# Output products of pairs 0 to 3 with split operands, and new instruction lists, in attention gated by a feed-forward net

## The diff under test

The output products of pairs 0 to 3 are made of three products of split operands in place of one plain product. GpSimd splits the first four blocks of the output weights into the buffers of w1's split (WOS), once w1 has been read for the last time. DVE splits z of each of the four pairs (OS) into the buffers of the split weights `w_hi` and `w_lo`, once the weights that lay there have been read for the last time. The splits of weight chunks 2 and 3 move from ScalarE (high part) and DVE (rest) to GpSimd (WH, WS). The order in all five lists is new; on TensorE L.6 and O.0 now stand ahead of PV.6, S.7 is finished ahead of them, and LL.0 stands ahead of PV.7.0, LL.1 ahead of PV.7.5. Of the lists only the ends of TensorE's and DVE's and all of GpSimd's are shown.

```diff
     "pe": [
...
-        "PV.5.4 PV.5.5 S.7.0 S.7.1 S.7.2 PV.6.0 PV.6.1 PV.6.2 PV.6.3 PV.6.4 PV.6.5 L.5 L.6 S.7.3 S.7.4 S.7.5 PV.7.0",
-        "PV.7.1 PV.7.2 PV.7.3 PV.7.4 PV.7.5 LL.0 LL.1 O.0 O.1 O.2 O.3 O.4 O.5 O.6 LO.0 LO.1",
+        "PV.5.2 PV.5.3 PV.5.4 PV.5.5 S.7.0 S.7.1 S.7.2 S.7.3 S.7.4 S.7.5 L.6 O.0 PV.6.0 PV.6.1 PV.6.2 PV.6.3 PV.6.4",
+        "PV.6.5 LL.0 PV.7.0 PV.7.1 PV.7.2 PV.7.3 PV.7.4 LL.1 PV.7.5 O.1 O.2 O.3 O.4 O.5 O.6 LO.0 LO.1",
...
     "dve": [
...
-        "B.6.5 M.4.5 K.7.1 Q.7 RR.2 M.5.0 T.6 K.7.0 B.7.0 M.5.1 M.5.2 B.7.1 RR.3 M.5.3 B.7.2 M.5.4 B.7.3 M.5.5 M.6.0",
-        "B.7.4 M.6.1 RR.4 M.6.2 B.7.5 M.6.3 M.6.4 T.7 M.6.5 M.7.0 M.7.1 M.7.2 M.7.3 RR.5 RR.6 M.7.4 M.7.5 G LL.0 LZ.0",
-        "LL.1 LZ.1 LP LO.0 LO.1",
+        "B.6.5 K.7.0 RR.2 M.5.0 K.7.1 Q.7 M.5.1 T.6 M.5.2 B.7.0 M.5.3 M.5.4 M.5.5 B.7.1 B.7.2 M.6.0 M.6.1 B.7.3 M.6.2",
+        "B.7.4 M.6.3 RR.3 B.7.5 T.7 RR.4 M.6.4 OS.1 M.6.5 OS.2 M.7.0 M.7.1 M.7.2 RR.5 M.7.3 M.7.4 OS.3 M.7.5 RR.6 G",
+        "LL.0 LZ.0 LL.1 LZ.1 LP LO.0 LO.1",
     ],
     "pool": [
-        "NP.0 FH FL NP.1 W1S WS.0 WS.1 A.0.1 A.0.2 A.0.3 A.0.4 A.0.5 A.1.1 A.1.2 A.1.3 A.1.4 A.1.5 A.2.1 A.2.2 A.2.3",
-        "A.2.4 A.2.5 A.3.1 A.3.2 A.3.3 A.3.4 A.3.5 Z.0 A.4.1 A.4.2 A.4.3 A.4.4 A.4.5 Z.1 A.5.1 A.5.2 A.5.3 A.5.4 Z.2",
-        "A.5.5 A.6.1 A.6.2 Z.3 A.6.3 A.6.4 A.6.5 Z.4 A.7.1 A.7.2 A.7.3 Z.5 Z.6",
+        "NP.0 FH NP.1 FL W1S WS.0 WS.1 A.0.1 A.0.2 WOS WH.2 A.0.3 A.0.4 A.0.5 WS.2 A.1.1 A.1.2 WH.3 A.1.3 A.1.4 WS.3",
+        "A.1.5 A.2.1 A.2.2 Z.0 A.2.3 A.2.4 A.2.5 A.3.1 A.3.2 A.3.3 A.3.4 A.3.5 A.4.1 A.4.2 A.4.3 A.4.4 Z.1 A.4.5",
+        "A.5.1 A.5.2 A.5.3 A.5.4 A.5.5 Z.2 A.6.1 A.6.2 A.6.3 A.6.4 A.6.5 Z.3 A.7.1 A.7.2 A.7.3 Z.4 Z.5 Z.6",
     ],
...
+        SPLIT = 4
+        z_hi = [w_hi[:, :, :].rearrange("p r f -> p (r f)")[:, p * OWN:(p + 1) * OWN] for p in range(SPLIT)]
+        z_lo = [w_lo[:, :, :].rearrange("p r f -> p (r f)")[:, p * OWN:(p + 1) * OWN] for p in range(SPLIT)]
...
+                if e[0] == "WOS":
+                    for other in work:
+                        if reads(other, "w1") and other == last_reader["w1"]:
+                            pool.wait_ge(proj_full, use[other] + 1)
+                    pool.wait_ge(w1_lo_done, 1)
+                    pool.wait_ge(late_in, 32)
+                    wo_first = wo_sb[:, 0:SPLIT, :].rearrange("p n d -> p (n d)")
+                    nc.gpsimd.tensor_copy(w1_hi[:, :], wo_first).then_inc(wo_hi_done, 1)
+                    pool.wait_ge(wo_hi_done, 1)
+                    nc.gpsimd.tensor_tensor(w1_lo[:, :], wo_first, w1_hi[:, :].bitcast(F32), ALU.subtract)\
+                        .then_inc(wo_lo_done, 1)
+                if e[0] == "WH":
+                    pool.wait_ge(w_in[e[1]], 16)
+                    nc.gpsimd.tensor_copy(w_hi[:, e[1]], w_raw[:, e[1]]).then_inc(w_hi_done[e[1]], 1)
...
                     claim(e)
-                    pe.wait_ge(z_done, p + 1)
-                    if p < LAST - 1:
+                    if p < SPLIT:
+                        pe.wait_ge(wo_lo_done, 1)
+                        pe.wait_ge(z_split, p + 1)
+                    else:
+                        pe.wait_ge(z_done, p + 1)
+                    if p < SPLIT:
+                        cols = slice(p * P, (p + 1) * P)
+                        mm(end[:, 0, :], w1_hi[:, cols], z_hi[p], start=(p == 0), stop=False)
+                        mm(end[:, 0, :], w1_hi[:, cols], z_lo[p], start=False, stop=False)
+                        last = mm(end[:, 0, :], w1_lo[:, cols], z_hi[p], start=False, stop=False)
+                    elif p < LAST - 1:
                         last = mm(end[:, 0, :], wo_sb[:, p, :], z[:, p, :], start=(p == 0), stop=(p == LAST - 2))
...
-                if e[0] == "WS":
-                    split_w(e[1])
...
+                if e[0] == "OS":
+                    p = e[1]
+                    for other in work:
+                        for chunk in range((p * OWN) // (3 * CHUNK), ((p + 1) * OWN - 1) // (3 * CHUNK) + 1):
+                            if reads(other, chunk) and other == last_reader[chunk]:
+                                dve.wait_ge(proj_full, use[other] + 1)
+                    dve.wait_ge(z_done, p + 1)
+                    nc.vector.tensor_copy(z_hi[p], z[:, p, :]).then_inc(z_hi_done, 1)
+                    dve.wait_ge(z_hi_done, p + 1)
+                    nc.vector.tensor_tensor(z_lo[p], z[:, p, :], z_hi[p].bitcast(F32), ALU.subtract)\
+                        .then_inc(z_split, 1)
```

More of the change, by code:

```diff
@@ L46 @@
     "pe": [
[12 rows of a table removed]
[12 rows of a table added]
     ],
     "act": [
[7 rows of a table removed]
[7 rows of a table added]
     ],
     "dve": [
[9 rows of a table removed]
[9 rows of a table added]
     ],
     "pool": [
[3 rows of a table removed]
[3 rows of a table added]
     ],
     "sp": [
-        "RA.0 RB.0 RA.1 RC.0 RB.1 RA.2 RC.1 RA.3 RB.2 RB.3 RC.2 RA.4 RC.3 RB.4 RC.4 RA.5 RA.6 RB.5 RC.5 RB.6 RC.6",
+        "RA.0 RB.0 RA.1 RC.0 RB.1 RA.2 RC.1 RB.2 RA.3 RC.2 RB.3 RA.4 RC.3 RB.4 RA.5 RC.4 RB.5 RA.6 RB.6 RC.5 RC.6",
     ],
@@ L168, in attention_gated_by_ffn @@
         halves_before[e] = sum(entry[other] == entry[e] for other in work[:use[e]])
+    last_reader = {}
+    for e in work:
+        if e[0] in ("K", "Q", "V"):
+            for chunk in ((2 * e[1], 2 * e[1] + 1) if e[0] == "V" else (e[1] // 2,)):
+                last_reader[chunk] = e
+        if e[0] == "W1":
+            last_reader["w1"] = e
     first_of = {}
@@ L309, in attention_gated_by_ffn @@
         z_done = sem("z_done")
+        z_hi_done = sem("z_hi_done")
+        z_split = sem("z_split")
+        wo_hi_done = sem("wo_hi_done")
+        wo_lo_done = sem("wo_lo_done")
         gate_chain = sem("gate_chain")
@@ L336, in sums_of, with reads @@
                      STEP * (j + 1) == part.stop) for i, part in enumerate(ENDS) if STEP * j < part.stop]
+        def reads(e, chunk):
+            if e[0] == "V":
+                return chunk in (2 * e[1], 2 * e[1] + 1)
+            if e[0] == "W1":
+                return chunk == "w1"
+            return e[0] in ("K", "Q") and e[1] // 2 == chunk
         def bank_of(e):
@@ L822, in _ @@
         def _(dve):
[L823 to L826, removed]
             nc.vector.memset(warm[:, :], 0.0).then_inc(warm_ready, 1)
```

## The program it belongs to

```python
xn = layernorm(x)                                  # (4, 1024, 128)
k, q, v = (einsum('ihd,bpd->biph', W, xn) for W in (W_K, W_Q, W_V))
scores = tril(einsum('biph,biqh->biqp', k, q)) - 1e10 * (1 - tril(ones))
attn = softmax(scores / sqrt(64))
z = einsum('biph,biqp->biqh', v, attn)
s = einsum('df,bqf->bqd', W_O, z as (4, 1024, 1024))
h = relu(xn @ W1 + b1)                             # 128 -> 512
g = silu(h @ W2 + b2)                              # 512 -> 128
return x + s * g
```

## Where the time went without the edit

| what | value |
|---|---|
| time, median of 3 | 151.26 us |
| time of the profiled execution | 151.34 us |
| its span, slowest core | 149.5 us |
| TensorE busy | 143.3 us, 96% |
| weight loads busy (overlap TensorE) | 99.2 us, 66% |
| DVE busy | 107.1 us, 72% |
| ScalarE busy | 98.9 us, 66% |
| GpSimd busy | 89.1 us, 60% |
| TensorE in the chain that ended last | 92% |
| granted TensorE clock, die 0 and die 1 | 1.000 and 0.997 |

### Profiler output for the unedited kernel

How to read it: one execution, slowest core, us unless ns; L and a number is a source line. 1 busy time by engine, 2 the same in 40 slices (tenths; PEclk the granted TensorE clock), 3 DMA queues, 4 the chain that set the end, 5 groups by cost and what they waited for, 6 DMA issues and landing times.

```text
span 149.5 us, 3190 instructions; the slowest of 8 cores (148.8 to 149.5 us)
## 1 busy us (share of the span) xinstructions
PE 143.3 (96%) x1146; PEld 99.2 (66%) x1146; DVE 107.1 (72%) x285; ACT 98.9 (66%) x187; POOL 89.1 (60%) x89
## 2 busy tenths in 40 slices
PE   6799999999999999999999999999999999999990
PEld 4566665587756866774777886676847865688450
DVE  1869897658996786899789668977465822059983
ACT  3287899988786786688659886679877786250000
POOL 7465100004919099699638469996599999895220
PEclk9999999999999999999999999999999999999998
DMA  4898000000000000000002000200004020002102
GB/s 132 227 305 262 31 7 0 2 0 0 0 4 0 0 4 0 1 0 5 2 2 71 4 0 1 71 4 0 4 7 126 15 75 0 0 8 71 70 2 70
DMA packets 5371, 5.93 MB, mean 40 GB/s; under 512 B 2412, under 2 KB 3436, under 8 KB 5356
## 3 DMA queue, kind: packets, MB, share of 16 engines
q1 hardware_dynamic: 5068, 5.47, 12.5%
q10 hardware_dynamic: 288, 0.26, 0.5%
HBM read 5.41 MB, written 0.29 MB: 38 GB/s over the span
## 4 chain that ended last, share of the span: by engine, by line
PE 92%; DVE 3%; DMA 2%; issue 1%; ACT 0%; DVEq 0%
PE pair L633 25%; PE z_ps L649 21%; PE pair L608 10%; PE pair L494 5%; PE pair L509 4%; PE pair L499 4%; PE pair L671 4%; PE pair L574 3%; PE pair L575 2%; PE pair L576 2%; PE pair L659 2%; PE pair L595 2%; DMA tokens<-x 2%; PE z_ps L515 1%; PE pair L649 1%; PE pair L538 1%
## 5 line engine op out<-in xcount | busy, mean ns | idle before, releaser
L472 POOL TENSOR_TENSOR acc<-acc,prob 128x768 f32<-128x768 f32 (+5 forms) x44 | 52.1, 1183 | 12.7 <-DVE prob L936 8.3
L788 ACT ACTIVATE prob<-pair 128x896 f32<-128x896 f32 (+4 forms) x48 | 37.0, 812 | 13.6 <-PE pair L633 13.0
L649 PE MATMUL z_ps<-prob,vals 128*64 128x384 f32 (+7 forms) x248 | 34.1, 408 | 0.0
L649 PEld LDWEIGHTS z_ps<-prob,vals 128*64 128x64 f32 x248 | 15.6, 136 | 13.2 <-issue 10.0
L911 DVE CUSTOM_DVE_ANT_0 pair<-pair,consts_sb,part_max 128x256 f32<-128x256 f32 (+1 forms) x32 | 18.5, 623 | 7.0 <-PE pair L608 6.6
L911 DVE CUSTOM_DVE_ANT_0 pair<-pair,consts_sb 128x256 f32<-128x256 f32 (+1 forms) x32 | 17.1, 583 | 8.1 <-PE pair L608 7.9
L936 DVE SCALAR_TENSOR_TENSOR prob<-prob,seen_ps 128x128 f32<-128x128 f32 (+1 forms) x56 | 14.8, 294 | 11.3 <-ACT prob L788 11.3
L918 DVE TENSOR_REDUCE part_max<-pair 128x2 f32<-128x1024 f32 x16 | 19.1, 1221 | 4.1 <-PE pair L608 4.0
L709 ACT ACTIVATE less_max<-turned 4x128 fp32r<-4x128 f32 x64 | 19.7, 307 | 3.4 <-DVE turned L980 2.5
L633 PE MATMUL pair<-q_hi,k_lo 64*128 64x448 f32 (+7 forms) x128 | 20.7, 311 | 0.0
L465 POOL COPY acc<-prob 128x128 f32<-128x128 f32 x8 | 2.3, 291 | 30.7 <-DVE prob L936 30.5
(11 more groups left out here) (102 smaller groups left out, 230.9 us busy)
## 6 DMA issues: line engine op xcount, KB each, us to landing
tokens<-recip_rows SPq DMA_DIRECT2D x14, 128.0 KB, 3.2
early<-wqkv SPq DMA_DIRECT2D x3, 384.0 KB, 9.4
wo_sb<-wo SPq DMA_DIRECT2D x1, 512.0 KB, 8.5
tokens<-x ACTq DMA_DIRECT2D x2, 128.0 KB, 3.4
tokens<-x SPq DMA_DIRECT2D x2, 128.0 KB, 3.2
early<-w SPq DMA_DIRECT2D x1, 256.0 KB, 4.3
early<-wqkv SPq DMA_DIRECT2D x1, 256.0 KB, 5.4
w_sb<-w SPq DMA_DIRECT2D x1, 256.0 KB, 8.3
```

What stands on the lines that cost most here:

```text
L472: nc.gpsimd.tensor_tensor(a[:, :, q0:OWN], a[:, :, q0:OWN], prob[:, slot % RING, :, col:col + queries_of(j)], ALU.add)\
L649: last = mm(bank[lo_half(h), to:to + q1 - q0], vals[:, HOME[p // 2], j, (p % 2) * P + h * DH:(p % 2) * P + (h + 1) * DH], prob[:, (p * NS ...
L788: nc.scalar.activation(prob[:, slot % RING, :, 0:width], pair_of(e)[:, :, 0:width], ACT.Exp)\
```

## On the chip

Change in run time: +1.1%.

The changed kernel takes 152.71 us (median of 4 runs) against 151.25 us of the kernel before on the same chip: a ratio of 1.0108, with a 95% interval from 1.0088 to 1.0127. It is slower by about 1.5 us. The profiled execution took 153.18 us, and its slowest core spans 151.3 us.

The account below looks back on a forecast made before the run. The prediction took TensorE to bound the kernel: 151.26 less 0.8 us for cheaper output products made 150.46 us, and with a small wait of some tenths left in the lists 150.6 us, range 149.6 to 152.2.

Parts of the forecast that it names:

- TensorE bounds the kernel, and what counts is its time: Whole kernel: TensorE, busy without a gap for twenty us from 60 and from 120 to 137, sets the time.
- Three split products save 0.19 us a pair, 0.8 us in all: Output products of pairs 0 to 3: three split products take 0.70 us against 0.89 plain, about 0.8 us saved in all.
- DVE's eight added operations are off the path, since DVE has 11 of 17 us idle: DVE, stretch from 120 us: eight more operations, two weight splits fewer, fit its idle time if the lists are well set.
- a small wait in the lists: New lists: a small wait of some tenths left in them, taking the sum from 150.46 to 150.6 us.
- At the end masks and gate come 2 us earlier on DVE, and its chain lets the saving through: Kernel's end: S.7 ahead of PV.6 brings pair 7's masks and the gate some 2 us earlier; DVE had 0.48 us spare.
- The way to the other side: LL.0 ahead of PV.7: GpSimd's sum only 1.3 us earlier costs over 1 us; with a like early wait, 152.5 us.

## Review

### Why the prediction was wrong

The main cause of the loss is this. The change has DVE split z of four pairs with instructions that read SBUF while GpSimd reads SBUF too. There they hold each other up: DVE's copy of 512 columns and its subtraction took 2.0 to 4.1 us together, where the same two reading PSUM took 1.4, and GpSimd's sums beside them grew by 0.26 to 0.34 us each. TensorE then waits twice: 0.86 us near 77 us for low parts of projections that stand behind the first split on DVE, and 0.81 us ahead of LL.0 for a sum of GpSimd that 0.93 us of such growth had made late. With the four splits of z left out, the products multiplying what lay in the buffers, the kernel took 151.09 us; with splits in the same places that read PSUM, and so split other data, 151.17 us; the kernel before beside them took 151.52 us. The changed kernel, run at another time, took 152.71 us against 151.25. The first wait also follows the split core by core: it was 0.53 us where the copy took 0.42 and the subtraction 1.66, and 1.43 us where they took 1.32 and 1.67.

The Trainium skill, page "SBUF — State Buffer", section "Who interferes with whom", says that DVE and GpSimd share one pair of SBUF ports as an exclusive lock. By it, a DVE instruction with two SBUF inputs contends with a GpSimd instruction that reads SBUF, so does a copy in a two-port mode, and a DVE instruction with at most one SBUF input outside those modes doesn't. The trace agrees: the subtraction with both inputs in SBUF took 1.10 to 2.19 us and ended 0.55 us after GpSimd's instruction each time, the one with one input in PSUM took 0.69 each time. The same section says that "PE and ACT never wait on anyone"; that is about ports, and here TensorE waited 0.86 and 0.81 us for the results of DVE and of GpSimd.

Step by step:

- **TensorE bounds the kernel, and what counts is its time.** Right. First to last matmul grew by 1.40 us, and the spans of the cores by about as much.
- **Three split products save 0.19 us a pair, 0.8 us in all.** The mechanism is right, the size a little too large: O.0 to O.6 fell from 6.21 to 5.66 us, by 0.55. A split product took 0.23 us, but the first of O.0 and the first of O.1, each behind another kind of work, 0.34, and the last of O.0 0.32. With the new order alone and plain products they took 6.32 us, so the saving is 0.66 us in that order. The kernel with the products and without the splits of z took 151.09 us against 151.52 of the kernel before, 0.3% less by these medians (ratio over all executions 0.9946, 0.9911 to 0.9982).
- **DVE's eight added operations are off the path, since DVE has 11 of 17 us idle.** This is the step that failed. It counted the operations and did not price them: the sum adds 0.14 us for a small wait in the lists, and the splits brought TensorE's waits of 0.86 and 0.81 us. An idle share says that there is room, not that an operation has its usual length there, nor that nothing stands behind it. DVE's work grew by 9.8 us: the four splits took 5.5 us of copies and 6.6 us of subtractions, and two weight splits had gone. The kernel before shows already that length depends on the neighbour: DVE's subtraction of weights of 768 columns took 948 ns at 28.6 us, with GpSimd idle, and 1202 ns at 60.2 us, with GpSimd busy (duration min/median/max in ns, first and last start):

```profile
L825 DVE TENSOR_TENSOR w_lo<-early,w_hi x2: 948/1075/1202, 28.6 to 60.2; 128x768 fp32r<-128x768 f32 x2
```

- **At the end masks and gate come 2 us earlier on DVE, and its chain lets the saving through.** DVE was indeed not what the end waited for: it had 1.65 us to spare before the sum of outputs. But not for the reason given. The gate's first operation began at 134.81 us, later than the 133.69 of the kernel before, since the split of pair 3's z stands ahead of it with 4.1 us; TensorE was late by more, as LL.0 came late. With splits that read PSUM it began at 132.25 us, on the core that ended last.
- **The way to the other side: LL.0 asks for a sum of GpSimd 3 us earlier, costs over 1 us, and another wait makes 152.5 us.** Nearly the measured time, and the wait was there, 0.81 us. But its cause was named wrongly, and the second wait was not behind GpSimd's early work but behind DVE's first split, so that the number came close is in part luck. With the same lists and no splits of z the step to LL.0 took 0.05 us, as the third sum then came 2.3 us earlier than in the kernel before (at 133.4 us against 135.7, mean of the cores, with plain products) and not 1.3: its place is well chosen. Moving it behind PV.7.1 gained nothing (16.37 us from the end of O.0 to the last matmul against 16.31), since TensorE then waits for ScalarE to empty z_ps. The chance given to it, and the top of the range at 152.2, were too low.

The sum, from the traces: 0.42 us for the new lists, less 0.66 for the products, plus 0.86 and 0.81 for the two waits make 1.43 us; measured were 1.40. No run took the 0.42 apart, so what makes them stays open. The interval of the run with the new lists alone (0.9972 to 1.0043) does not tell them from nothing.

### What to carry to other kernels

Price every operation that a change adds to an engine with spare time, by a row of the same form beside the same neighbour, and look at what stands behind it in that engine's order. Work that DVE does with two operands from SBUF, or a plain copy from SBUF to SBUF, beside a busy GpSimd, ended in this kernel 0.3 to 0.6 us after the GpSimd instruction that was running when it began: the copy took 0.84 to 2.26 us in most places and 0.42 with the way free, the subtraction 1.10 to 2.20. So its price is read from the length of GpSimd's instructions beside it, and GpSimd pays something as well. Reading from PSUM, so that at most one operand comes from SBUF, made both 0.7 us. If a wait is cured by moving an operation, ask what its old place was hiding: here both moves only changed where TensorE waited.

### What the runs showed of the hardware

The copy of 512 columns from SBUF to SBUF is the quickest of these instructions when it gets in between two of GpSimd's, and among the slowest when not. On the eight cores of the changed kernel the first of the four took 0.42, 0.47, 0.47, 0.64, 0.72, 0.74, 1.32 and 1.47 us, all in the same place of the same list, as GpSimd's instructions fell a little earlier or later; moved to 105.6 us it took 2.26 us. The same copy from PSUM (of 64 columns, read eight times) took 0.68 to 0.69 us everywhere. So taking its operand from PSUM gave up 0.26 us at best and gained up to 1.6. And an instruction with one operand in PSUM and one in SBUF, the low part of a projection, took 0.64 to 0.69 us even where GpSimd was busy all through it:

```profile
L926 DVE SCALAR_TENSOR_TENSOR q_lo<-pair,q_hi 128x512 fp32r<-128x512 f32 x8 | 5.5, 682 | 0.3 <-ACT q_hi L753 0.3
```
